# ScalarE issues the expert weights; size registers loaded four at a time, nested conditions for row pieces

**Trace summary.** The page is one execution under the profiler, slowest core; times in us unless marked ns, Lnnn a source line. Parts: engine busy times, 40 slices in busy tenths (PEclk is TensorE's granted clock), DMA queues, the critical chain, the costliest instruction groups (busy, mean ns, idle before and its releaser), DMA issues.

```text
span 633.1 us, 13037 instructions
## 1 busy us (share of the span) xinstructions
PE 529.2 (84%) x2669; PEld 396.2 (63%) x2670; DVE 306.1 (48%) x814; ACT 190.2 (30%) x398; POOL 301.6 (48%) x251
## 2 busy tenths in 40 slices
PE   0899998989999978999887988797877988899930
PEld 0535454353455557898766867686766877788920
DVE  8635558574782224444442543343534444535515
ACT  0112212211301113344432443342433343434410
POOL 6001027477576721477643553354445353746640
PEclk9899899999999999999987999797999899989975
DMA  6829949487424325899976987786877787988759
GB/s 202 247 86 350 298 130 310 156 281 252 142 106 141 116 89 129 184 200 193 206 191 163 194 200 168 179 197 142 188 180 180 183 180 186 220 226 186 135 110 333
DMA packets 87780, 119.62 MB, mean 189 GB/s; under 512 B 12480, under 2 KB 73648, under 8 KB 87664
## 3 DMA queue, kind: packets, MB, share of 16 engines
q1 hardware_dynamic: 65632, 85.46, 45.7%
q0 software_dynamic: 22032, 32.85, 25.8%
HBM read 78.88 MB, written 39.39 MB: 187 GB/s over the span
## 4 chain that ended last, share of the span: by engine, by line
PE 46%; SPq 23%; issue 15%; DVE 10%; DMA 5%; ACT 1%; POOLq 0%; POOL 0%; DVEq 0%
PE bank L1075 11%; SPq L403 6%; SPq L313 6%; PE bank L1015 5%; PE bank L936 5%; PE bank L886 4%; PE bank L1105 4%; PE bank L1106 4%; PE bank L1027 3%; SPq L394 3%; SPq L371 3%; SPq L370 3%; PE bank L957 3%; DMA wt<-in_wdt 2%; DVE M L749 2%
## 5 line engine op out<-in xcount | busy, mean ns | idle before, releaser
L511 POOL DMA_INDIRECT acc<-sil,sids x64 | 97.4, 1522 | 104.3 <-ACT sil L599 92.2
L511 POOL DMA_INDIRECT acc<-OH,sids x63 | 95.8, 1521 | 89.4 <-ACT OH L599 73.0
L494 POOL DMA_INDIRECT slot_rows<-ctok,sli x96 | 94.8, 987 | 81.3 <-DVE sli L689 51.3
L1075 PE MATMUL bank<-xgT,wb 128*128 128x192 f32 (+5 forms) x456 | 92.7, 358 | 28.7 <-issue 16.3
L1075 PEld LDWEIGHTS bank<-xgT,wb 128*128 128x128 f32 (+1 forms) x456 | 77.3, 196 | 38.2 <-issue 32.5
L850 DVE TENSOR_TENSOR hh<-sg,bank 48x384 f32<-48x384 f32 x64 | 35.6, 556 | 112.4 <-ACT sg L588 112.3
L1106 PE MATMUL bank<-wt,hh 128*128 128x256 f32 x276 | 82.7, 381 | 0.0
L586 ACT ACTIVATE sg<-bank 128x384 f32<-128x384 f32 x64 | 31.4, 491 | 93.5 <-PE bank L1075 93.5
L1106 PEld LDWEIGHTS bank<-wt,hh 128*128 128x128 f32 x276 | 53.0, 192 | 7.4
L1075 PE MATMUL bank<-xT_g,hT 128*128 128x192 f32 (+5 forms) x228 | 46.4, 358 | 8.4 <-DMA wt<-in_wdt 5.6
L1075 PE MATMUL bank<-x_g,h0T 128*128 128x256 f32 (+5 forms) x204 | 42.4, 360 | 8.3 <-DMA wt<-in_wdt 6.0
(11 more groups left out here) (180 smaller groups left out, 683.4 us busy)
## 6 DMA issues: line engine op xcount, KB each, us to landing
cw<-in_cW SPq DMA_DIRECT2D x64, 256.0 KB, 3.9
wb<-in_wblk SPq DMA_DIRECT2D x32, 496.0 KB
cw<-slot_rows SPq DMA_DIRECT2D x94, 136.0 KB
h0T<-in_wblk SPq DMA_DIRECT2D x16, 496.0 KB
hT<-in_wblk SPq DMA_DIRECT2D x16, 496.0 KB
acc<-zrow POOLq DMA_DIRECT2D x2, 2432.0 KB
slot_rows<-blank SPq DMA_DIRECT2D x64, 68.0 KB, 3.2
cw<-acc SPq DMA_DIRECT2D x8, 512.0 KB, 6.0
```

The costliest lines, as they stand in the source:

```text
L494: pool.indirect_dma_start(slots_d, bass.IndirectOffsetOnAxis(sli[:, g % 2, k, t:t + 1], 0), ctok[:, g % 2, t, :], None, bounds_check=SLOTS ...
L511: pool.indirect_dma_start(acc[u % 2], bass.IndirectOffsetOnAxis(sids[0:rows, u % SR, j:j + 1], 0), yo[u % UE][0:rows, j, :], None, compute ...
L1075: ins = mm(bank[o][0:m, lo:hi], w(b, c), xgT[u % UE][:, c, lo:hi], start=c == 0, stop=c == DC - 1)
```

**Old kernel.**

| | before |
|---|---|
| median of 3 runs | 636.83 us |
| the profiled execution's own time | 634.79 us |
| its span | 633.1 us |
| PE, busy | 529.2 us (84%) |
| PE weight loads, busy | 396.2 us (63%) |
| DVE, busy | 306.1 us (48%) |
| ACT, busy | 190.2 us (30%) |
| POOL, busy | 301.6 us (48%) |
| mean granted TensorE clock | 0.953 of 2.4 GHz |
| DMA queues, share of 16 engines | hardware queue 45.7%, software queue 25.8% |

**Reference program.**

```python
scores = softmax(x @ gate_w.T)                      # (2048, 64)
topk_w, topk_idx = top_k(scores, 6)                 # normalised weights
# rows of each expert, at most C = 2 * 192 = 384 of them, in buf (E, C, D)
g = einsum('ecd,efd->ecf', buf, w_gate)             # D = 256, F = 176
u = einsum('ecd,efd->ecf', buf, w_up)
eo = einsum('ecf,edf->ecd', silu(g) * u, w_down)
y  = zeros.at[st].add(eo[se, pos_c] * weight)       # scatter-add by token
return x + y + shared_swiglu(x)
```

**Patch.** ACT, no longer SP, issues the two weight DMAs: in its step e, after the copy for expert e+2, those of expert e+3. The registers are read four experts at a time and without a bounds check. `by_pieces` is nested, so that a small expert meets fewer branches, and for SP each piece that is not loaded adds its 16 to the semaphore of the row loads, so that PE can wait for a constant count. `GATHERED` and the five DVE instructions that made it are gone, and `s_flags` is raised in three steps, so that SP and PE may go on before `LANDED` is made.

```diff
-SIZE, LANDED, GATHERED, UNUSED = range(4)
+SIZE, UNUSED, LANDED = range(3)
+READ = 4
...
-        def by_pieces(eng, size, work):
-
-            with eng.If(size > 0):
+        def by_pieces(eng, size, work, done):
+
+            with eng.If(size > 1):
                 work(0, P)
+                with eng.If(size > 2):
+                    work(1, P)
+                    with eng.If(size > 3):
+                        with eng.If(size > 4):
+                            work(2, P)
+                        with eng.Else():
+                            work(2, H)
+                    with eng.Else():
+                        eng.sem_inc(done or s_tick, 16)
+                with eng.Else():
+                    work(1, H)
+                    eng.sem_inc(done or s_tick, 16)
             with eng.Else():
-                work(0, H)
-            for j in range(1, TJ):
-                with eng.If(size > 2 * j):
-                    work(j, P)
+                with eng.If(size > 0):
+                    work(0, P)
                 with eng.Else():
-                    with eng.If(size > 2 * j - 1):
-                        work(j, H)
-                    with eng.Else():
-                        eng.sem_inc(s_tick, 1)
+                    work(0, H)
+                eng.sem_inc(done or s_tick, 32)
...
             def get(what, e, u):
-                if (what, u) not in known:
-                    known[what, u] = eng.value_load(facts[0:1, what, bass.ds(e, 1)], min_val=0, max_val=SLOTS - H if what == UNUSED else 16 * (TJ * E + TJ))
-                return known[what, u]
+                lead = u % READ
+                if (what, u - lead) not in known:
+                    known[what, u - lead] = nc.values_load_multi_w_load_instructions(
+                        facts[0:1, what, bass.ds(e - lead, READ)], engines=[eng.engine],
+                        skip_runtime_bounds_check_because="a count of conditions, or a row number clamped to the table by the minimum with CAP")[1]
+                return known[what, u - lead][lead]
...
+        def weights(eng, e, b):
+            eng.dma_start(wb[b], wblk[bass.ds(e, 1), :, :].rearrange("a p n -> p (a n)")).then_inc(s_wb[b], 16)
+            eng.dma_start(wt[b][0:FT], wdt[bass.ds(e, 1), :, :].rearrange("a p n -> p (a n)")).then_inc(s_wb[b], 16)
...
-            sp.wait_ge(s_flags, 1)
+            sp.wait_ge(s_flags, 2)
...
-                by_pieces(sp, size, load)
+                by_pieces(sp, size, load, s_xg[u % UE])
...
             def step(e, u):
                 start(e, u)
-                if not (isinstance(e, int) and e >= E - UE):
-                    sp.wait_ge(s_dp, 2 * e + 2)
-                    sp.sem_inc(s_tick, 1)
-                    weights(e + UE, u % UE)
                 if not (isinstance(e, int) and e >= E - UE - 3):
...
-            pool.wait_ge(s_flags, 1)
+            pool.wait_ge(s_flags, 3)
...
-                size, landed = get(SIZE, e, u), get(LANDED, e, u)
+                size, landed = get(SIZE, e, u), pool.value_load(facts[0:1, LANDED, bass.ds(e, 1)], min_val=16, max_val=16 * (TJ * E + TJ))
...
                     tokens(e + 2, u + 2)
+                if not first and not (isinstance(e, int) and e - 1 >= E - UE):
+                    weights(act, e - 1 + UE, (u - 1) % UE)
...
-            flink(v.tensor_scalar(last_wait[:, :], seen[:, E - 2:E], 16.0, 16.0, ALU.mult, ALU.add))
-            for u in range(UE):
-                last = v.tensor_tensor_scan(seen[:, u:E:UE], onesf[:, 0:E:UE], tiles_f[:, u:E:UE], 0.0, ALU.mult, ALU.add)
-            flink(last)
-            v.tensor_scalar(facts[:, GATHERED, :], seen[:, :], 16.0, None, ALU.mult).then_inc(s_flags, 1)
+            v.tensor_scalar(last_wait[:, :], seen[:, E - 2:E], 16.0, 16.0, ALU.mult, ALU.add).then_inc(s_flags, 1)
...
-                gathered = get(GATHERED, e, u)
                 size = get(SIZE, e, u)
-                pe.wait_ge(s_xg[u % UE], gathered)
+                pe.wait_ge(s_xg[u % UE], (16 * TJ // UE) * (e - u % UE + UE))
```

More of the change, by code:

```diff
@@ L170, in program @@
         wt = [wt4[:, i, :] for i in range(UE)]
-        facts = sb("facts", [P, 4, E], I32)
+        facts = sb("facts", [P, 3, E], I32)
         unused = sb("unused", [P, E])
@@ L367, in _ @@
                 sp.dma_start(sds[0:n, c, :], sd[lo:lo + n, :]).then_inc(s_ws, 16)
-            def weights(e, b):
-                sp.dma_start(wb[b], wblk[bass.ds(e, 1), :, :].rearrange("a p n -> p (a n)")).then_inc(s_wb[b], 16)
-                sp.dma_start(wt[b][0:FT], wdt[bass.ds(e, 1), :, :].rearrange("a p n -> p (a n)")).then_inc(s_wb[b], 16)
             for g in range(G - 1):
@@ L382, in _ @@
             sp.wait_ge(s_wz, 1)
-            weights(0, 0)
-            weights(1, 1)
+            weights(sp, 0, 0)
+            weights(sp, 1, 1)
             sp.wait_ge(s_up, DC * G)
-            weights(2, 2)
-            weights(3, 3)
+            weights(sp, 2, 2)
+            weights(sp, 3, 3)
             sp.wait_ge(s_const, 3)
-            sp.wait_ge(s_flags, 1)
+            sp.wait_ge(s_flags, 2)
             get, start = notes(sp, 0)
@@ L518, in scatters @@
                 pool.sem_inc(s_tick, 1)
-                by_pieces(pool, size, scatter)
+                by_pieces(pool, size, scatter, None)
             def step(e, u):
@@ L787, in _ @@
                 group(g)
-            steps = [0]
+            steps = [1]
             def flink(ins):
@@ L795, in flink @@
                 dve.wait_ge(s_fl, steps[0])
-            steps[0] = 1
             dve.wait_ge(s_fl, 1)
-            with nc.allow_low_precision(reason="counts up to 4 are exact"):
-                v.reduce_sum(facts[:, SIZE, :], more[:, :, :].rearrange("p i e -> p e i"), AX.X)
-            v.tensor_tensor(facts[:, UNUSED, :], unused[:, :], e_off[:, :], ALU.add)
+            with nc.allow_low_precision(reason="counts up to 5 are exact"):
+                v.reduce_sum(facts[:, SIZE, :], more[:, :, :].rearrange("p i e -> p e i"), AX.X).then_inc(s_flags, 1)
+            v.tensor_tensor(facts[:, UNUSED, :], unused[:, :], e_off[:, :], ALU.add).then_inc(s_flags, 1)
             flink(v.tensor_tensor(tiles_f[:, :], more[:, SIZES.index(P), :], more[:, SIZES.index(2 * P), :], ALU.add))
@@ L1119, in down @@
                 tile(1).then_inc(s_dp, 1)
-            pe.wait_ge(s_flags, 1)
+            pe.wait_ge(s_flags, 2)
             pe.sem_inc(s_tick, 1)
```

**Forecast.** SP's saturated instruction stream was taken as the bound; relieved, PE's stage would be 314 + 13 + 5 + 5 = 337 us in place of 374, so 636.8 - 37 = 600 us, range 586 to 618.

**Outcome.** New time over old: 0.924, so faster.

The changed kernel takes 589.31 us (median of 4 runs, 587.45 to 590.39) against 637.52 us of the kernel before (4 runs); the ratio is 0.924, 95% interval 0.919 to 0.928: 48 us faster. The forecast of 600 us was right in sign and mechanism and 11 us too careful.

A forecast was written before the change was run, and what follows sets the result against it.

The forecast's parts named there:

- What bounds the kernel before: Expert stage: SP is saturated with its own instructions, 6.02 us a step against PE's 5.84, so PE waits for late-issued transfers.
- SP's new step: SP's instruction stream: its step falls from 6.0 to 3.9 us, 5.2 at worst, under PE's 5.3.
- What PE can do: PE in the expert stage: four terms sum to 337 us in place of 374, a gain of 37 us.
- work at full clock: PE's busy time in the expert stage: 327.1 us x 0.96 = 314 us stays.
- loop turns: PE at the two turns of the hardware loop: standstill and slow groups of 13.4 us, of which 13 kept.
- remaining waits for DMAs: PE's waits for weights, 7.4 us of cover against 6.04 us of landing: 5 us allowed, bounds 0 and 20.
- ACT at no cost: ACT's step: issuing a 1.1 us DMA pair beside the copy delays PE by nothing; some 1.9 us are free.
- rival A: Expert stage: transfers become the bound; at 190 GB/s it takes 354 us, the kernel 617 us; chance 0.17.
- Rival B: ACT's loop: slow issue of 2.2 us makes 36 small experts take 4.8 for 4.23 us, 621 us; chance 0.10.
- C: ACT's loop: issue above 3.2 us makes each step longer than before; at 3.5 us, 653 us; chance 0.02.
- D: PE's unnamed gaps are its own fetching or counting, or weights waited for engines; nothing moves, 636 us; chance 0.04.
- theory S: Expert stage, the prediction's view: SP's instruction stream is saturated, and only its step against PE's counts.

The follow-up runs named there:

- the unrolled kernel: The changed kernel with 32 steps in the hardware loop's body in place of 16 (UL = 32), so the loop never turns: 576.9 us, ratio 0.901.
- a stage at 230: The changed kernel with one more DMA of 128 KB, to a tile nobody reads, in each of SP's steps: 593.0 us, ratio 0.930.

**Why the prediction was right, point by point.**

**What bounds the kernel before**: right. SP's stream sets the pace. It is shown from both sides: three unlike ways of shortening it (fewer DMAs, cheaper loads, constant step numbers) bring 45 to 46 us each, and lengthening it takes 39 of 46 back. A direct sign is there, too: in the 276.9 us of the earlier trace rows SP never waits.

**SP's new step**: right in what it decides, and too careful in size. The load of four costs 0.31 us and little beside, not 0.9 in all, and there are 9 of them in 16 steps, not 10 (36 in the kernel: 5 ahead of the loop, 27 in its three passes, 4 behind). From 246.71 to 506.28 us 51 of SP's steps take 259.6 us, of which it waits 99.1: 3.1 us of its own work a step, where I had 3.9. It had no consequence, since SP was under PE either way.

**What PE can do**: the step that was mis-sized. Four terms, as forecast and as measured in a stage of 326.3 us (I had counted from 234 to 608 us, 1.4 us less than the stage as it is measured here): work at full clock 314 and 310.3 (313.6 less the 3.3 us that the two groups behind the turns ran slow); loop turns 13 and 10.7 (4.62 + 2.79 idle, and the 3.3); first and last steps 5 and 5.3 (1.6 + 1.4 + 0.9, and 1.4 of the 8.8 "issue"); remaining waits for DMAs 5 and none. The first is an error of reading: busy time times a mean clock of 0.96, a figure of two digits taken over idle time too, isn't the work at full clock; the unrolled kernel does it in 309.7 us. The last was an allowance against a landing time of 6.0 us in a single row. In the unrolled kernel, with more traffic, the weights' large DMA lands after 3.9 us at the median and 4.9 at most, the small one behind it, which the earlier trace rows has, after 4.9 and 6.0:

```profile
DMA to landing us min/median/max: 3.2/3.9/4.9
```

```profile
DMA to landing us min/median/max: 3.3/4.9/6.0
```

The 6.0 us was thus the upper end of what happens, and cover of 7.4 us was enough for it. The two errors (3.7 and 5) with the turns (2.3) make 11 us, the whole difference to 600.

**ACT at no cost**: right in effect, by too small a margin and for a reason that was incomplete. The pair does run beside the copy. But the room behind it was not 0.8 us more; one unused load of 0.57 us is felt (6.1 us). Whoever puts a third DMA there pays.

**Issuing from two engines.** The rule of the Trainium skill that issuing from several engines saves only the sequencer's time (DMA: Bandwidth & Descriptors, section Issuing engines are not separate DMA queues) is borne out: with SP's time saved elsewhere, the separate queue brought nothing, 326.3 us both ways. Its remark that this time is "usually small relative to the DMA itself" holds here for a single one, 0.34 us against 3 to 6 us of landing. The reading that I gave it in rival A, by which the move brings next to nothing, does not follow from it: the issues, loads and branches of a step add up on one sequencer, and their 6.0 us a step were the bound. The shared descriptor generator with its lock (the Trainium skill, Perfetto Trace Analysis, section DMA Instruction — HWDGE (DVE, Sync)) left little trace. ACT's large DMA took a median of 0.346 us where SP's had 0.341 to the same tile, its small one 0.376 where SP's had 0.336. The longest small one, 1.62 us, is hardly longer than the 1.53 us of the kernel before, where SP issued alone, so it doesn't point to two sequencers in each other's way. Rival B did not come about:

```profile
L346 ACTq DMA_DIRECT2D wb<-in_wblk x30: 334/346/395, 248.7 to 535.9; - x30
L347 ACTq DMA_DIRECT2D wt<-in_wdt x60: 337/376/1617, 249.3 to 544.7; - x60
```

**The rivals.** A would have decided below 200 GB/s; a stage at 230 cost 1 us more. B and C have a loop that exists, but it is two steps long, and an added X costs half. D, no relief, is refuted; of its "own fetching" only the loop turns are left, 7.4 of the 8.8 us of "issue". What I did not have among the rivals is that one part would nearly do, the move or the loads of four, so that the move is superfluous once the other parts are there.

**Still open**: why PE's jump back takes 4.7 and 5.9 us. The stillness goes with the loop and stands in that one instruction; whether it is the fetching of instructions no run here shows. Nor did I try the unrolled kernel with weights back on SP, which by theory S should be as fast.

**What to carry to other kernels.**

An engine that only issues DMAs has no busy row and can still be the bound: divide the time between its first and last issue by the steps, and look whether it ever waits. Where it never does, shorten its stream by whatever is cheapest (constants in place of register arithmetic, registers read several at a time) before moving work to an engine that computes, and stop once it begins to wait; the parts do not add up. On the engine that takes the work, find the loop it sits in and count over how many steps it closes.

**What was unexpected of the hardware.**

- On SP, reading four values from SBUF into registers took 0.306 us at the median, reading one 0.273 us.
- Constant step numbers, with the loop gone, shortened SP's step from 6.02 to 5.16 us over the same 46 steps.
- The jump back of the loop took PE's sequencer 5.90 and 4.74 us in the changed kernel, and every other engine's at most 0.07 us.
- An engine's sequencer that is stopped at a wait loses its lead: PE began 0.86 to 0.88 us after the end of the operation it waited for, though without a wait it runs gaplessly past the same branches. Where no branch stood behind the wait it was 0.27 us.
- After 4.6 and 2.8 us of idle time at the loop turns, PE's next twelve matmuls took 4.54 and 4.30 us in place of 2.76. The granted clock was 0.62 and 0.66 of 2.4 GHz in these two stretches (332.89 to 337.43 and 412.03 to 416.33 us), so partly at the lower level of 1.2 GHz, and 1.00 in the stretch right behind each: such a slow spell is one group long.
